# A second expert layer as a stream of 122 packed row tiles, with its index tables made by one-hot products

## The edit

In the second mixture an expert's rows are packed into tiles of 128: two tiles for each of the 32 experts, and 42 spare tiles, which experts with more than 256 rows take in order; the shared expert's 16 tiles come last. The 122 tiles run as one unrolled stream. Each spare tile gets a weight set of its own, gathered by an indirect DMA with an index made in route; weights pass through three raw buffers, the first three filled during route. Rows are stationary and 512 weight columns (gate and up side by side) move, so the inner activations are transposed on TensorE before the down product. GpSimd splits one of six weight pieces of each set. Combining and storing move into the same stage. In both mixtures the table of tokens is made by products of one-hot matrices on TensorE, and the scatters are gone.

```diff
-            sp.dma_start(m.table.rearrange("(n p) o -> n (p o)", p=P), zero[0:GT, :]).then_inc(zeroed, 16)
+            if m.shared:
+                for e in range(RAWS):
+                    sp.dma_start(t.raw[e][:, 0:KD * 2 * I1], g["wgu1"][NSH + e, :, :, :].rearrange("p k i -> p (k i)")).then_inc(raw_in, 16)
+                    sp.dma_start(t.raw[e][:, KD * 2 * I1:], g["wd1"][NSH + e, :, :].rearrange("(p i) d -> p (i d)", i=I1 // P)).then_inc(raw_in, 16)
...
-                for c in range(KT):
-                    put_token(pool, t, m, dslot, tokid, c).then_inc(scattered, 16)
-                pool.wait_ge(scattered, 16 * KT)
+            pool.wait_ge(slots_ready, 1)
+            for c in range(1, KT, 2):
+                pool.tensor_scalar(at_row[:, c, :], iota_row[:], row_of[:, c:c + 1], None, ALU.is_equal).then_inc(rows_odd, 1)
...
-                pe.wait_ge(tab_in, 16)
-                pe.transpose(ps_tab[:, 0:GT], tab[0:GT, :], t.ident[0:GT, 0:GT]).then_inc(tab_tr, 1)
+            for c in range(KT):
+                pe.wait_ge(tiles_put, c + 1)
+                pe.wait_ge(rows_odd if c % 2 else rows_even, c // 2 + 1)
+                mm = pe.matmul(ps_tab[:, 0:GT], at_row[:, c, :], at_tile[:, c, :], start=c == 0, stop=c == KT - 1)
+            mm.then_inc(tab_made, 1)
...
+            link(dve.tensor_copy(slot_i[:], slotf[:]))
+            link(dve.tensor_scalar(row_i[:], slot_i[:], P - 1, None, ALU.bitwise_and))
+            link(dve.tensor_copy(row_of[:], row_i[:]))
             dve.sem_inc(slots_ready, 1)
+            link(dve.tensor_tensor(tile_of[:], slotf[:], row_of[:], ALU.subtract))
+            for c in range(KT):
+                dve.tensor_scalar(at_tile[:, c, :], iota_tile[:], tile_of[:, c:c + 1], tokid[:, c % NT:c % NT + 1],
+                                  ALU.is_equal, ALU.mult).then_inc(tiles_put, 1)
+                if c % 2 == 0:
+                    dve.tensor_scalar(at_row[:, c, :], iota_row[:], row_of[:, c:c + 1], None, ALU.is_equal).then_inc(rows_even, 1)
...
+                link(dve.tensor_scalar(spare_e[:], spare_e[:], float(NSH * P), tokid[:, 0:1], ALU.add, ALU.add))
+                link(dve.tensor_copy(t.widx[:], spare_e[:]))
...
+            dve.wait_ge(tab_made, 1)
+            link(dve.tensor_copy(t.gidx[:, 0:GT], ps_tab[:, 0:GT]))
...
+def tile_experts(nc, t, g, m, out):
+    I = I1
+    IT = I // P
+    W = KD * 2 * I + IT * D
+    HELD = KD + IT - 1
+    SETS = E1 + SPARE + 1
+    BUFS = 3
...
+    sets, tiles = [], []
+    for e in range(E1):
+        sets.append(("solid", e))
+        done = max(0, e - 2) * SPARE // (E1 - 3), max(0, e - 1) * SPARE // (E1 - 3)
+        sets += [("spare", j) for j in range(done[0], min(done[1], SPARE))]
+    sets.append(("shared", 0))
...
+    for i in range(LOOPS):
+        q = until[-1] if until else HELD + KD
+        for _ in range(4):
+            if q < SETS * HELD:
+                n, k = q // HELD, q % HELD
+                if n < BUFS or i > last[n - BUFS] + (0 if k < KD else 2):
+                    q += 1
+        while q < SETS * HELD and first[q // HELD] + (-1 if q % HELD < KD else 1) <= i:
+            q += 1
+        until.append(q)
+    todo = [(tt + d, k) for tt in range(0, NT, 2) for k in range(K1) for d in range(2)]
+    MIX0, MIX = SHARED0 + 7, 3
+    def mixed(i):
+        return range(min(len(todo), max(0, i - MIX0) * MIX), min(len(todo), max(0, i + 1 - MIX0) * MIX))
+
...
+            def load_set(n):
+                kind, at = sets[n]
+                e = 0 if kind == "shared" else NSH + at
+                raw_free(sp, n)
+                sp.dma_start(t.raw[n % RAWS][:, 0:KD * 2 * I], g["wgu1"][e, :, :, :].rearrange("p k i -> p (k i)")).then_inc(raw_in[n % RAWS], 16)
+                sp.dma_start(t.raw[n % RAWS][:, KD * 2 * I:W], g["wd1"][e, :, :].rearrange("(p i) d -> p (i d)", i=IT)).then_inc(raw_in[n % RAWS], 16)
...
+            def gather_set(n):
+                j = sets[n][1]
+                raw_free(pool, n)
+                idx = bass.IndirectOffsetOnAxis(ap=t.widx[:, j:j + 1], axis=0)
+                pool.indirect_dma_start(out=t.raw[n % RAWS][:, 0:KD * 2 * I], out_offset=None, in_=g["wgu1"].rearrange("e p k i -> (e p) (k i)"),
+                                        in_offset=idx, bounds_check=last_row, oob_is_err=False).then_inc(raw_got[n % RAWS], 16)
+                pool.indirect_dma_start(out=t.raw[n % RAWS][:, KD * 2 * I:W], out_offset=None,
+                                        in_=g["wd1"].rearrange("e (p i) d -> (e p) (i d)", i=IT),
+                                        in_offset=idx, bounds_check=last_row, oob_is_err=False).then_inc(raw_got[n % RAWS], 16)
+
+            def split_own(n):
+                cols = slice(W - D, W)
+                raw_landed(pool, n)
+                if n >= BUFS:
+                    pool.wait_ge(y_made, last[n - BUFS] + 1)
+                pool.tensor_copy(w_h[n % BUFS][:, cols], t.raw[n % RAWS][:, cols]).then_inc(own_high, 1)
+                pool.wait_ge(own_high, n + 1)
+                pool.tensor_tensor(w_l[n % BUFS][:, cols], t.raw[n % RAWS][:, cols], w_h[n % BUFS][:, cols].bitcast(F32), ALU.subtract).then_inc(own_low, 1)
...
+            for i in range(LOOPS):
+                was = until[i - 1] if i else HELD
+                for n in range(1, SETS):
+                    if was < HELD * (n + 1) <= until[i]:
+                        split_own(n)
+                for n in refilled(i):
+                    if sets[n][0] == "spare":
+                        gather_set(n)
+                if XR <= i + XR < SHARED0:
+                    gather_x(i + XR)
+            for c in range(YR):
+                pool.wait_ge(y_out[c], 16 * len(range(c, SHARED0, YR)))
+            for n in range(len(todo)):
+                gather_row(n)
...
+            def gate_up(u):
+                n = tiles[u][0]
+                pe.wait_ge(x_low, u + 1)
+                pe.wait_ge(w_low, HELD * n + KD)
+                if u >= 2:
+                    pe.wait_ge(h_made, u - 1)
+                for k in range(KD):
+                    mm = three(ps_gu[u % 2][:], (xT_h[u % TR][:, k, :], xT_l[u % TR][:, k, :]),
+                               (w_h[n % BUFS][:, part(k)], w_l[n % BUFS][:, part(k)]), k == 0, k == KD - 1)
+                mm.then_inc(gu_made, 1)
...
+            def down(u):
+                n = tiles[u][0]
+                pe.wait_ge(h_low, u + 1)
+                pe.wait_ge(w_low, HELD * (n + 1))
+                pe.wait_ge(own_low, n + 1)
+                if 2 <= u < SHARED0 + 2:
+                    pe.wait_ge(y_put, u - 1)
+                if u >= SHARED0 + 2:
+                    pe.wait_ge(added, add_no["shared", u - 2 - SHARED0] + 1)
+                for it in range(IT):
+                    mm = three(ps_y[u % 2][:], (hT_h[u % 2][:, it, :], hT_l[u % 2][:, it, :]),
+                               (w_h[n % BUFS][:, part(KD + it)], w_l[n % BUFS][:, part(KD + it)]), it == 0, it == IT - 1)
+                mm.then_inc(y_made, 1)
+
+            turn_x(0)
+            turn_x(1)
...
+            def high_w(q):
+                n, k = q // HELD, q % HELD
+                raw_landed(act, n)
+                if n >= BUFS:
+                    act.wait_ge(gu_made if k < KD else y_made, last[n - BUFS] + 1)
+                act.copy(w_h[n % BUFS][:, part(k)], t.raw[n % RAWS][:, part(k)]).then_inc(w_high, 1)
...
+            for i in range(LOOPS):
+                if 0 <= i - 3 < SHARED0:
+                    put(i - 3)
+                for q in range(until[i - 1] if i else HELD + KD, until[i]):
+                    high_w(q)
+                if i < TILES:
+                    gate(i)
...
-def moe_layer(nc, t, g, m):
+def moe_layer(nc, t, g, m, out=None):
...
         route(nc, t, g, m)
-        experts(nc, t, g, m)
-        combine(nc, t, g, m)
+        if m.shared:
+            tile_experts(nc, t, g, m, out)
+        else:
```

More of the change, by code:

```diff
@@ L730, in _ @@
             dve.wait_ge(y_added, TB * PAIRS)
+FAR = 65536.0
 def route(nc, t, g, m):
@@ L738, in route @@
     SLOTS = E * cap
-    GT = SLOTS // P
+    GT = ROUTED if m.shared else SLOTS // P
     with Scope(nc, f"rt{m.name}") as s:
@@ L759, in route @@
         keep, base, slotf = s.sb("keep", [P, KT]), s.sb("base", [P, KT]), s.sb("slotf", [P, KT])
[L761 to L765, removed]
+        tokid = s.sb("tokid", [P, NT])
+        iota_row, iota_tile = s.sb("iota_row", [P, P]), s.sb("iota_tile", [P, GT])
+        slot_i, row_i = s.sb("slot_i", [P, KT], I32), s.sb("row_i", [P, KT], I32)
+        row_of, tile_of = s.sb("row_of", [P, KT]), s.sb("tile_of", [P, KT])
+        if m.shared:
+            spare, more, delta, base_e = (s.sb(n, [P, E]) for n in ("spare", "more", "delta", "base_e"))
+            cum = [s.sb(f"cum{j}", [P, E]) for j in range(2)]
+            spare_e = s.sb("spare_e", [P, SPARE])
+            place, beyond = s.sb("place", [P, F, E]), sel[:, 0:F, :]
+            raw_in = s.sem("raw_in")
```

(127 more changed lines are left out.)

245 lines of the change are left out of this document (228 added, 17 removed).

## The program it belongs to

```python
x = x + latent_attention(layernorm(x), ctx)         # layer 0 attention
x = x + ffn0(layernorm(x))                          # 8 experts, 2 of them per token
x = x + causal_attention(layernorm(x), ctx)         # layer 1 attention
x = x + ffn1(layernorm(x))                          # below; x is (4, 512, 512), 2048 tokens

def ffn1(hidden_states):        # H = 512, I = 256, E = 32, K = 4, T = 2048
    residual = hidden_states
    x = rmsnorm(hidden_states, norm_w)
    N, C = T * K, 2 * T * K // E                    # 8192 choices, 512 places per expert
    scores = softmax(x @ gate_w.T)
    topk_w, topk_ids = top_k(scores, K)
    topk_w = topk_w / sum(topk_w)
    flat_ids, flat_w = topk_ids.reshape(-1), topk_w.reshape(-1)
    order = argsort(flat_ids)
    sorted_eid, tok = flat_ids[order], order // K
    pos = arange(N) - starts[sorted_eid]
    buf = zeros((E, C, H)).at[sorted_eid, pos].set(x[tok], mode='drop')
    g, u = split(einsum('ech,ehf->ecf', buf, w13))
    eo = einsum('eci,eih->ech', silu(g) * u, w2)
    routed = zeros_like(x).at[tok].add(eo[sorted_eid, pos] * flat_w[order][:, None])
    shared = silu(x @ shared_gate_w) * (x @ shared_up_w) @ shared_down_w
    return residual + routed + shared
```

## Baseline

| | |
|---|---|
| device time, median of 3 | 3345.55 us (3344.05 to 3349.7) |
| the profiled execution's own time | 3340.88 us |
| its span in the profile | 3339.2 us |
| mean granted clock of TensorE | 0.905 |
| busy: TensorE, VectorE, ScalarE, GpSimd | 81%, 57%, 44%, 41% |
| HBM read, written | 235.31 MB, 74.58 MB |

### Its profile

One profiled execution on the slowest core, in us unless ns is written; L12 is line 12 of the kernel. 1 busy time (PEld: TensorE's weight loads), 2 busy tenths in 40 slices (PEclk: granted clock), 3 DMA queues, 4 the chain that ended last, 5 costly groups with the idle time before them and its releaser, 6 DMA issues. The chain is left out here.

```text
span 3339.2 us, 48045 instructions
## 1 busy us (share of the span) xinstructions
PE 2710.5 (81%) x16514; PEld 2253.4 (67%) x16514; DVE 1913.4 (57%) x3639; ACT 1461.1 (44%) x3105; POOL 1372.2 (41%) x1059
## 2 busy tenths in 40 slices
PE   5599999999999997549991788888556999999930
PEld 4488888888878886439980566666545777777720
DVE  2467767766776665225534666565553555555544
ACT  2466666666656664123321655555222333433300
POOL 0577677867776674232105111111056222222226
PEclk8799999999999999569995898999578999999975
DMA  9211111111111110133414000000134555555536
GB/s 364 89 51 59 42 42 64 53 48 51 64 42 50 42 47 26 51 126 138 150 48 139 1 4 4 1 1 1 55 127 146 176 182 191 198 177 182 182 131 196
DMA packets 112490, 312.33 MB, mean 94 GB/s; under 512 B 15076, under 2 KB 21172, under 8 KB 105396
## 3 DMA queue, kind: packets, MB, share of 16 engines
q1 hardware_dynamic: 86836, 236.48, 19.8%
q0 software_dynamic: 25472, 73.47, 7.2%
HBM read 235.31 MB, written 74.58 MB: 93 GB/s over the span
## 5 line engine op out<-in xcount | busy, mean ns | idle before, releaser
L377 POOL TENSOR_SCALAR la_prob<-la_prob,la_rsum 128x1024 f32<-128x1024 f32 x256 | 725.7, 2846 | 328.3 <-DVE la_rsum L637 327.9
L627 DVE TENSOR_TENSOR la_pt_l<-la_ps_t,la_pt_h 128x512 fp32r<-128x512 f32 x512 | 348.9, 687 | 129.2 <-ACT la_pt_h L541 125.3
L541 ACT CAST la_pt_h<-la_ps_t 128x512 fp32r<-128x512 f32 x512 | 296.3, 588 | 219.2 <-PE la_ps_t L460 219.2
L632 DVE TENSOR_REDUCE la_nmax<-la_ps_s 128x1 f32<-128x1024 f32 x256 | 306.8, 1220 | 99.0 <-PE la_ps_s L448 98.7
L548 ACT ACTIVATE la_prob<-la_ps_s,la_nmax 128x1024 f32<-128x1024 f32 x256 | 287.0, 1121 | 155.3 <-DVE la_nmax L632 147.0
L460 PE MATMUL la_ps_t<-all_ident,la_prob 128*128 128x128 f32 x2048 | 313.4, 276 | 23.8 <-DVE la_pt_l L627 20.7
L476 PE MATMUL la_ps_o<-la_pt_h,la_kv_h 128*128 128x256 f32 x1024 | 329.6, 322 | 1.1 <-DVE la_pt_l L627 0.8
L460 PEld LDWEIGHTS la_ps_t<-all_ident,la_prob 128*128 128x128 f32 x2048 | 238.7, 141 | 88.4 <-issue 40.6
L477 PE MATMUL la_ps_o<-la_pt_l,la_kv_h 128*128 128x256 f32 x1024 | 288.6, 282 | 0.0
L478 PE MATMUL la_ps_o<-la_pt_h,la_kv_l 128*128 128x256 f32 x1024 | 288.2, 281 | 0.0
L1115 POOL TENSOR_TENSOR ex_turn<-ex_turn 128x1 f32<-128x1 f32 x40 | 21.8, 545 | 560.3 <-DVE ex_idx L1234 560.2
(11 more groups left out here) (279 smaller groups left out, 7278.5 us busy)
## 6 DMA issues: line engine op xcount, KB each, us to landing
y<-ex_y SPq DMA_DIRECT2D x184, 256.0 KB, 2.0
ex_wgu<-in_wgu SPq DMA_DIRECT2D x36, 1024.0 KB, 5.0
la_mo<-out_weights SPq DMA_DIRECT2D x32, 1024.0 KB, 4.9
ex_wd<-in_wd SPq DMA_DIRECT2D x44, 512.0 KB, 7.4
la_rec<-pair_weights SPq DMA_DIRECT2D x32, 640.0 KB, 4.0
ex_wgu<-in_wgu SPq DMA_DIRECT2D x8, 1408.0 KB, 7.2
out_weights<-fold_mo SPq DMA_DIRECT2D x16, 512.0 KB, 4.2
xn<-rt_xn SPq DMA_DIRECT2D x32, 256.0 KB, 2.5
```

The costliest lines, as they stand in the source:

```text
L377: pool.tensor_scalar(prob[:, v % 2, a, d, :], prob[:, v % 2, a, d, :], rsum[:, n % 8:n % 8 + 1], None, ALU.mult).then_inc(normed, 1)
L541: act.copy(pt_h[:, n % RING, :], ps_t[m % 2][:]).then_inc(turn_high, 1)
L627: dve.tensor_tensor(pt_l[:, n % RING, :], ps_t[m % 2][:], pt_h[:, n % RING, :].bitcast(F32), ALU.subtract).then_inc(turn_low, 1)
L632: dve.tensor_reduce(nmax[:, n % 8:n % 8 + 1], ps_s[a][:], AX.X, ALU.max, negate=True).then_inc(maxed, 1)
```

## Forecast, written ahead of the run

The prediction took TensorE's products to bound the second expert layer. It summed 2440 - 40 + 25 + 12 + 562 + 110 = 3109 us, plus 6 between span and device time, to 3116 us, range 3060 to 3200.

## Measured

The edit saved 7.7% of the run time.

| | before | after |
|---|---|---|
| device time, median | 3344.8 us (3343.78 to 3349.7, 4 runs) | 3087.3 us (3083.38 to 3090.67, 4 runs) |
| ratio, 95% interval | | 0.9227, 0.9211 to 0.9243 |
| span of the profiled execution | 3339.2 us | 3081.5 us |
| TensorE, VectorE, ScalarE, GpSimd busy | 81%, 57%, 44%, 41% | 86%, 65%, 52%, 49% |

A forecast was written before the change was run, and what follows sets the result against it.

The forecast's parts named there:

- the routed tiles: Second expert layer: 106 routed tiles at 5.3 us each were to make 562 us.
- the end: From first shared tile to kernel end: about 110 us, with gathers beside the shared tiles (80 us), starting some 12 us in.
- The pace of a tile: Routed stream of the second expert layer: 5.3 us a tile, the same as the forecast read from the kernel before.
- TensorE's need in the new stream: Second expert layer: about 5.0 us a tile, with 18 products as before and two hidden transposes added.
- That crowding: Routed stream: four engines and the DMA lie close together, so 5.3 us a tile was taken.
- the forecast of 4.7 us a tile for DMA: Routed stream: 74 weight sets, 106 gathers and 106 stores, some 171 MB at 346 GB/s, take 495 us.
- The rival told of in the forecast: Second expert layer: doubled weight traffic starves TensorE; 7.8 us a tile, about 3380 us; slower overall had chance 0.03.
- VectorE and GpSimd: Routed stream: VectorE about 3.9 us a tile with splits of 0.687 us; GpSimd about 4.5 with gathers and its split.
- The start: Up to the second layer's experts: 2440 us before, less 40 for the first layer, plus 25 and 12.
- the second layer's table: Token table moves ahead of the second layer's experts: plus 25 us.
- filling the pipeline: Start of the second layer's stream: plus 12 us.
- The last 6 us: Added to the sum of 3109 us for the difference between span and device time, giving 3116 us.

## Review

### Why the prediction was nearly right, and what its sum had wrong

The forecast was 3116 us in a range of 3060 to 3200; measured were 3087.3 us, 257 us under the kernel before. Direction and mechanism held: TensorE's products bound the layer before and after. Two terms of the sum were mis-sized and partly cancelled: the routed tiles took 48 us less than forecast, the end 20 us more.

**The main cause.** TensorE issues its products without a gap in the second expert layer, and the change gives it fewer: 122 tiles in place of 144. Computing all 144 again, in the new structure, cost 97 us by the ratios of the runs and 105 us by the spans of the two profiled executions. Two pieces in which TensorE had no work to do came off the path as well: making the first layer's token table again by 32 scatters cost 41 us, and putting the additions of gathered rows behind the shared tiles cost 38 us. The rest, some 80 us, was not taken apart by runs. The traces of the two profiled executions show in it a beat of 4.79 us a tile in place of 4.91 (17 us) and TensorE's waits for gathered rows and for the token table inside the old stage, which are gone (25 us). The part behind the experts is 83 us shorter, 45 more than the 38 of the additions; the reload of the shared experts' rows (20 us) with its addition (8.7 us), which is gone too, is part of that. Against these stands the second layer's longer route: from TensorE's last product for the ranks to the layer's first product it was 33.1 us and is 52.2, so it takes 19 us back.

**The pace of a tile: forecast 5.3 us, measured 4.85.** This is the step that failed. The 106 routed tiles were to take 562 us; they took 514 (2437.8 to 2951.4, with the first tiles' slower start; 4.79 each in the steady stream). The forecast took an expert's time from a window of 620 us of the kernel before, by the count of its matmul records. That quotient is 20.4 us an expert, 5.1 a tile, and was rounded up to 21 and 5.3. The window also held 19 us in which TensorE waited once for gathered rows and the token table (14.0 and 5.2 us); without them it is 19.8 us. The timeline of the kernel before has 19.65 us from one expert's first product to the next one's, 4.91 a tile. So TensorE's need in the new stream came out at 5.0 us where it is 4.79, and another 0.3 was added because four engines and the DMA stood close together. That crowding cost nothing: TensorE was busy 489.4 of 490 us. Each tile has two transposes more, but waits went at the same time: TensorE had waited for VectorE's low parts and copies 28.8 us in 144 tiles, and in the new stream it waited for VectorE 3.7 us in all.

**Weight traffic: the forecast of 4.7 us a tile for DMA was sound, and was no cost.** The kernel moved 334 GB/s at a share of 0.92. Without the loads of the 42 spare sets the time stayed within 5 us. But little was left: with 14 products a tile in place of 18 the pace fell from 4.78 to 4.64 us over all routed tiles, to 4.74 in the middle of the stream, and the time by 24 us; with those loads gone too the pace fell to 3.92 us and the time by 103. TensorE's 4.79 and the 4.74 that the loads then allowed lie 1% apart. That the limit of the loads was the busy DMA (0.94 to 0.96) and not the order in which they were issued is likely and was not tested by a run of its own. The rival told of in the forecast, a DMA that starves TensorE, was that near to being true; its price of 7.8 us a tile was not, and no row stood behind that price.

The Trainium skill (DMA: Bandwidth & Descriptors, Specifications) gives about 358 GB/s as a core's share of HBM. The 344 GB/s of the run with 14 products lie 4% under it as a mean, but single slices of 12 us in the changed kernel read up to 409 GB/s, so over such short stretches it was no ceiling here.

**VectorE and GpSimd.** Forecast were 3.9 us a tile for VectorE with splits of 0.687 us. A weight split took 0.918 us in the mean, and VectorE was busy 438 of 490 us, 4.3 us a tile. GpSimd, forecast at 4.5, was busy 3.5 us a tile. The subtraction of transposed rows, which reads PSUM, kept its length (684 ns before, 679 after). The Trainium skill (SBUF — State Buffer, Who interferes with whom) says that a VectorE instruction with two SBUF inputs contends with a GpSimd instruction that reads SBUF. The trace agrees: the two-input split is 34% longer in the mean with GpSimd's own splits beside it, the PSUM one not at all. With four tiles for every expert, where the splits stand further apart, the two cases can be seen one by one:

```profile
2606.83 1.28 POOL L1472 TENSOR_TENSOR ex_w_l<-moe_raw,ex_w_h 128x512 fp32r<-128x512 f32 x1
2607.17 1.49 DVE L1621 TENSOR_TENSOR ex_w_l<-moe_raw,ex_w_h 128x512 fp32r<-128x512 f32 x1 [1.13 <-ACT ex_w_h L1572]
...
2616.78 2.50 DVE L1621 TENSOR_TENSOR ex_w_l<-moe_raw,ex_w_h 128x512 fp32r<-128x512 f32 x4 [1.13 <-ACT ex_w_h L1572]
```

The split that starts inside GpSimd's subtraction takes 1.49 us, and four with nothing of GpSimd's splits beside them take 2.50 together. In the changed kernel this cost no time, as TensorE had no gap meanwhile.

**The end: forecast 110 us from the first shared tile, measured 130.** The first gather went out 13 us into the shared tiles, where 12 were forecast. But the 64 gathers took 109 us, 1.7 us each and not 1.4. Of the 21.9 us that GpSimd waited for row buffers, 16.6 are one wait:

```profile
2973.63 1.01 POOL L1487 DMA_INDIRECT ex_row<-y,moe_slot  x1 [0.30 <-issue]
2991.20 1.44 POOL L1487 DMA_INDIRECT ex_row<-y,moe_slot  x1 [16.56 <-DVE all_x L1657]
```

```profile
2989.69 2.07 DVE L1657 SCALAR_TENSOR_TENSOR all_x<-ex_row,moe_gate,all_x 128x512 f32<-128x512 f32 x3
```

After eight gathers all row buffers were full, and VectorE's first addition, which frees one, stands only at 2989.7 us, since the kernel starts the additions seven steps of its loop behind the first shared tile. From there on the gathers came 1.48 us apart. The forecast had no term for this wait; by its size it is most of the 20 us. No run started the additions earlier, so what that gives is not shown.

**The start: forecast 2437 us, measured 2437.8, in part by luck.** The first layer was to gain 40 us, 50 of TensorE's idle time less 10 for the new products. It gained 40.9 (its experts start at 1420.4 us, before at 1461.3), but both terms were 10 us too small: TensorE had stood 60.5 us for the scattered table, and the new one takes it 21.5, 7.7 of waiting and 13.9 of products. For the second layer's table 25 us and for filling the pipeline 12 had been added without a row behind them; the table's last product ends at 2425.5 us and the first expert product comes 12.3 later. In four other kernels that are the same up to that point the first product stands at 2440.5 to 2447.4 us, so the match to 1 us is chance. The last 6 us, between the span of one execution and the median of the times, are for the most part that the profiled execution was a fast one: within one execution the two differ by 1.7 to 1.9 us. The sum itself comes to 3115.

### What to carry to other kernels

Take the pace of a loop from two starts of the same instruction in the timeline, not from a long window divided by a count: the window here held 19 us of waits that came once, and the pace was taken 8% above the beat of 4.91 us. Weight traffic may be doubled to save tiles as long as its time a tile, by the busy share and GB/s of the trace, stays under TensorE's; when the two meet, as here at 4.79 and 4.74 us, further cuts in products return little until bytes are cut too (24 us alone, 103 with both). Where TensorE has no gap, first count what stands before and behind it: the first layer's table and the hidden additions gave 79 us here, against 97 for 22 tiles. And where one engine fills a ring of buffers that another empties, look at when the first one is emptied, and not only at the rate: here that was one wait of 16.6 us.

### What was not expected of the hardware

Sixteen DMA engines at 0.92 to 0.94 busy, fed by both queues at once, with row gathers and row stores among the 8 KB weight rows, left TensorE 0.6 us of idle time in 490: three raw buffers and six row buffers covered landings of 6 to 9 us in the median. A VectorE split with both inputs in SBUF ran between 672 and 1784 ns, with a median of 679 and a mean of 918: at least half are untouched, and others are held by up to 1.1 us.
